# Routing for the second experts moved from a stage of its own into the steps of the attention ahead of it

## The chip, the cores and the metric

The kernel runs on one core of one Trainium2 chip. A time is the device time of one execution in microseconds (us); the figure for the kernel before is the median of three executions. One further execution was taken with the hardware profiler, and every row below is from that one. The engines are called PE or TensorE (matrix products), DVE or VectorE, ACT or ScalarE, POOL or GpSimd, and SP or SyncE, which issues transfers.

## The reference

The input x has 16 sequences of 512 rows of 256 numbers. Four blocks follow one another, each added to its input, except the last, which replaces it:

```
x = x + attention_a(layernorm(x))       # windowed, 16 heads of 16
x = x + experts(layernorm(x))           # top 1 of 16
x = x + attention_b(layernorm(x))       # causal, 16 heads, gated per head
x = x + experts(layernorm(x))           # the same experts' weights
```

The experts take each of the 8192 rows to one of 16:

```
gate = softmax(xr @ Wg); idx = argmax(gate); gates_s = gate[idx]
loc  = running count of rows that chose the same expert before this one
valid = loc < 512
h = relu(rows of expert e @ w1[e]);  out = h @ w2[e]
combined = out * gates_s * valid
```

So each row needs its normalised values, 16 logits, the place of their largest, the softmax's value there, and how many earlier rows chose the same expert. That last count runs through all rows in order. A row past an expert's 512th adds nothing.

## The kernel before

The kernel runs five stages one after another; each has its own buffers and semaphores, and a barrier of all engines closes each (line 80). In every stage each engine runs its own program, whose order is written out by hand, and semaphores tie the programs together.

1. `stage_a` (line 147): the first attention, a batch of 512 rows (four tiles of 128) at a time. The routing of the first experts is worked into it: `normalise2`, `turned2`, `logits`, `choose`, `settle_places`, `count`, and GpSimd's `scatter`, which writes each row (256 values, mean, deviation, gate and row number: 260 numbers, `PAY`) by an indirect transfer to its place in the table `rows` in DRAM. What follows its last batch is therefore the rest of a routing and no stage.
2. `stage_experts` "m" (line 848): per expert it loads 512 rows and the weights, normalises, turns, multiplies, and scatters the answers onto x.
3. `stage_b` (line 1524): the second attention. It is a pipeline over batches in steps k = 1 to 18 (`steps`, line 1634). In step k TensorE projects batch k, makes the scores of batch k-1 and the weighted sums of batch k-2, and finishes batch k-3 (`fin`: turning back the sums, output projection, and on VectorE the addition to the residual, line 2008, which SP then stores in x3). The 16 heads of a step stand in four groups of four. For each head TensorE makes the transposed scores (`weights`, line 2262, bank p_t) of the older batch, of which ScalarE takes the exponential (line 1871), and the scores (`scores`, line 2249, bank p_s) of the newer one, of which VectorE takes the maxima (`maxima`, line 2038; the reductions are line 2042). TensorE writes the next head's scores into a bank of p_s when VectorE has read the last ones out of it, and weights into p_t when ScalarE has. Behind each group TensorE makes the sums (line 2286) and VectorE copies them (line 2011). Behind the last group VectorE splits the maxima into three bf16 parts (lines 2031 to 2035, b_mpart), which TensorE turns at the start of the next step (line 2161). Steps 16, 17 and 18 lack the parts for which no batch is left.
4. `stage_moe` "n" (line 1037), the only stage that still routes by itself: it loads x3 in 8 chunks of 8 tiles, normalises, turns, makes the logits, chooses, counts, scatters 64 tiles of rows, copies x3 to the output, and then runs the second experts with the same loop as `stage_experts`. The first two experts' weights are loaded while it routes.

The expert loops are the same before and after the change, but for their line numbers. The lines in which VectorE works through a step of `stage_b` are, ahead of the heads, `ob` (line 1987), `projected` (1901, 1903), the weights' factor (2000), `values` (1909) and the residual additions (2008). ScalarE splits the projected queries ahead of the heads (`highs`, line 1804). GpSimd in a step places values and, at heads 12 and 13, adds value tiles (lines 1763 and 1764).

## Time and profile before

| | |
|---|---|
| median of three executions | 2693.42 us (2693.41 to 2694.45) |
| profiled execution, its own time | 2691.83 us |
| its span | 2690.1 us |
| PE busy | 2424.8 us (90%) |
| DVE busy | 1440.5 us (54%) |
| ACT busy | 955.4 us (36%) |
| POOL busy | 862.5 us (32%) |
| mean granted TensorE clock | 0.941 |
| chain that ended last: PE, by line | 19%, of it n_p_y L1459 8%, n_p_h L1450 8% |

A share of busy time is a mean over five stages with different limits: 90% on TensorE does not say that every stage waits for TensorE. In the profile's forty slices TensorE is at 9 nearly everywhere, and falls to 5 and 4 at the seams between stages, with its clock. The costliest line is VectorE's maxima of the second attention (L2042, 418.5 us in 1024 instructions), then ScalarE's exponentials there (L1871, 297.4 us). A view of rows names an instruction by engine, line, operation, output and inputs; at the end stands in brackets how long the engine was idle just before it, and what ended that.

### The profile page before, as it was taken

How to read it: one execution, taken by the hardware profiler on the slowest of the kernel's cores; microseconds unless marked ns; L12 is line 12 of the kernel's file. 1: busy time of each engine (PE TensorE's matmuls, PEld its weight loads, DVE VectorE, ACT ScalarE, POOL GpSimd, SP SyncE). 2: the span in 40 equal slices, each digit the busy share in tenths (PEclk: the TensorE clock that was granted, in tenths of full speed). 3: DMA queues.
4: the chain of work that ended last, by engine and by line, in shares of the span. 5: the costliest groups of instructions: out<-in, count | busy, mean ns of one | idle time of the engine just before them, and what ended most of it. 6: DMA issues, size and time to landing. Idle time of an engine off the chain costs nothing. (4 is left out here: it accounts for less than half of the span.)

```text
span 2690.1 us, 38378 instructions
## 1 busy us (share of the span) xinstructions
PE 2424.8 (90%) x14156; PEld 1549.4 (58%) x14156; DVE 1440.5 (54%) x3595; ACT 955.4 (36%) x1650; POOL 862.5 (32%) x906
## 2 busy tenths in 40 slices
PE   6999999569999995689999999999987749999998
PEld 3444444436666664356666666666654646666665
DVE  5899999612222224667667777667761542222221
ACT  4666665301011011145455555455443641101100
POOL 2567777711111111223343333342310361111111
PEclk9999999679999997689999999999998559999999
DMA  9001011132232225936756667656630922323221
GB/s 278 17 32 40 32 39 42 46 135 95 100 135 94 100 96 178 147 63 109 121 96 127 110 105 114 117 98 117 108 44 29 354 107 77 109 96 125 97 96 52
DMA packets 224182, 274.23 MB, mean 102 GB/s; under 512 B 20695, under 2 KB 203733, under 8 KB 224034
## 3 DMA queue, kind: packets, MB, share of 16 engines
q1 hardware_dynamic: 206806, 236.21, 36.7%
q0 software_dynamic: 12592, 33.26, 3.4%
q10 hardware_dynamic: 4636, 2.79, 0.4%
q8 instruction: 92, 1.51, 0.3%
q14 instruction: 56, 0.46, 0.1%
HBM read 180.04 MB, written 92.67 MB: 101 GB/s over the span
## 5 line engine op out<-in xcount | busy, mean ns | idle before, releaser
L2042 DVE TENSOR_REDUCE b_mneg<-b_p_s 128x1 f32<-128x512 f32 (+3 forms) x1024 | 418.5, 482 | 52.7 <-PE b_p_s L2259 51.7
L1871 ACT ACTIVATE b_pt<-b_p_t 128x512 f32<-128x512 f32 x448 | 297.4, 703 | 226.2 <-PE b_p_t L2271 226.2
L2258 PE MATMUL b_p_s<-b_ks,b_qs 96*128 96x512 bf16 (+3 forms) x1024 | 240.3, 310 | 13.5 <-issue 12.6
L2270 PE MATMUL b_p_t<-b_qs,b_ks 99*128 99x512 bf16 (+3 forms) x1024 | 234.3, 301 | 8.5 <-ACT b_pt L1871 7.2
L1008 PE MATMUL m_p_h<-m_xeT,m_w 128*128 128x512 f32 x512 | 224.4, 596 | 4.1 <-DMA m_w<-in_L_ffn_w 4.1
L1017 PE MATMUL m_p_y<-m_w,m_hT 128*128 128x256 f32 x1024 | 225.0, 380 | 1.5 <-issue 0.8
L1459 PE MATMUL n_p_y<-n_w,n_hT 128*128 128x256 f32 x1024 | 225.0, 380 | 1.5 <-issue 0.8
L1450 PE MATMUL n_p_h<-n_xeT,n_w 128*128 128x512 f32 x512 | 224.6, 597 | 0.9 <-DVE n_xeT L1344 0.9
L1017 PEld LDWEIGHTS m_p_y<-m_w,m_hT 128*128 128x128 f32 x1024 | 193.2, 190 | 30.9 <-issue 5.3
L1459 PEld LDWEIGHTS n_p_y<-n_w,n_hT 128*128 128x128 f32 x1024 | 193.2, 190 | 30.9 <-issue 5.2
L1169 POOL DMA_INDIRECT out_x<-n_ye,n_dest x64 | 63.0, 985 | 409.8 <-DVE n_ye L1359 403.1
L915 POOL DMA_INDIRECT x<-m_ye,m_dest x64 | 61.5, 961 | 412.2 <-DVE m_ye L969 412.2
L2259 PE MATMUL b_p_s<-b_mask_s,b_ident_b 128*128 128x128 bf16 x1024 | 192.0, 225 | 0.0
L2271 PE MATMUL b_p_t<-b_mask_t,b_ident_b 128*128 128x128 bf16 x1024 | 186.1, 220 | 0.0
L931 ACT ACTIVATE m_hT<-m_p_h 128x512 f32<-128x512 f32 x64 | 38.2, 597 | 371.8 <-PE m_p_h L1008 371.8
L2286 PE MATMUL b_p_p<-b_pt,b_vg 128*32 128x512 f32 (+3 forms) x2048 | 154.2, 441 | 17.2 <-ACT b_pt L1871 13.7
L1236 ACT ACTIVATE n_hT<-n_p_h 128x512 f32<-128x512 f32 x64 | 38.2, 597 | 368.8 <-PE n_p_h L1450 368.8
L1008 PEld LDWEIGHTS m_p_h<-m_xeT,m_w 128*128 128x128 f32 x512 | 98.0, 192 | 121.2 <-issue 115.9
L1450 PEld LDWEIGHTS n_p_h<-n_xeT,n_w 128*128 128x128 f32 x512 | 98.0, 192 | 118.2 <-issue 117.4
L1755 POOL COPY b_vg<-b_va 128x272 f32<-128x272 f32 x64 | 27.3, 427 | 403.8 <-PE b_p_p L2286 403.8
L2258 PEld LDWEIGHTS b_p_s<-b_ks,b_qs 96*128 96x128 bf16 x1024 | 101.7, 99 | 83.8 <-DVE b_mneg L2042 38.2
L2270 PEld LDWEIGHTS b_p_t<-b_qs,b_ks 99*128 99x128 bf16 x1024 | 99.9, 98 | 86.5 <-ACT b_pt L1871 32.1
(414 smaller groups left out, 4380.2 us busy)
## 6 DMA issues: line engine op xcount, KB each, us to landing
m_w<-in_L_ffn_w SPq DMA_DIRECT2D x32, 1024.0 KB, 8.4
n_w<-in_L_ffn_w SPq DMA_DIRECT2D x32, 1024.0 KB, 8.3
parts<-b_qp SPq DMA_DIRECT2D x16, 1536.0 KB, 6.0
b_qs<-parts SPq DMA_DIRECT2D x192, 128.0 KB, 4.7
b_ks<-parts SPq DMA_DIRECT2D x192, 128.0 KB, 7.3
b_xr<-x SPq DMA_DIRECT2D x17, 512.0 KB, 9.0
rows<-a_zero SPq DMA_DIRECT2D x16, 520.0 KB, 11.0
m_xe<-rows SPq DMA_DIRECT2D x16, 520.0 KB, 3.4
```

What stands on the lines that cost most here:

```text
L1008: last = mm(p_h[:, j % 2, :], w1_s[:, par, c, j * P:(j + 1) * P], xeT[:, c, :], start=c == 0, stop=c == DC - 1)
L1017: last = mm(p_y[:, c % 2, 0:D], hT[:, j, c * P:(c + 1) * P], w2_s[:, par, j, :], start=j == 0, stop=j == FC - 1)
L1169: dma = pool.indirect_dma_start(out[:, :], at, ye[:, par, c, :], None, bounds_check=N_TOK - 1, oob_is_err=False)
L1450: last = mm(p_h[:, j % 2, :], w1_s[:, par, c, j * P:(j + 1) * P], xeT[:, c, :], start=c == 0, stop=c == DC - 1)
L1459: last = mm(p_y[:, c % 2, 0:D], hT[:, j, c * P:(c + 1) * P], w2_s[:, par, j, :], start=j == 0, stop=j == FC - 1)
L1871: nc.scalar.activation(pt[:, g, lo:hi], scores, ACT.Exp).then_inc(exp_ev, 1)
L2042: red = lambda i, src: V.tensor_reduce(to(i), src, AX.X, ALU.max, negate=True)
L2258: mm(p_s[:, m, lo:hi], query(i), keys(i), start=True, stop=False, skip_group_check=True)
L2259: last = mm(p_s[:, m, hi - P:hi], ident_b[:, :], mask_s[:, :], start=False, stop=True, skip_group_check=True)
L2270: mm(p_t[:, bank, lo:lo + SEQ - j * P], key(j), queries(j), start=True, stop=False, skip_group_check=True)
L2271: last = mm(p_t[:, bank, lo:lo + P], ident_b[:, :], mask_t[:, :], start=False, stop=True, skip_group_check=True)
L2286: last = mm(p_p[g * GW:(g + 1) * GW, 0, b * P:SEQ], vg[:, b, g, :], pt[:, g, SPAN[b]:SPAN[b] + SEQ - b * P], start=b == 0, stop=b == BT - ...
```

## The change

The stage `stage_moe` goes, and with it x3. `stage_b` gets the gate weights, the table of row numbers, `rows` and the output; it writes the residual straight to the output, and routes batch r = k-4 in step k, so that there is a step 19. After it `stage_experts` "n" runs, as "m" does after `stage_a`. The residual rows stand in a ring of three batches `pay`, the normalised rows in `cx`, their transposes in `xT`; logits and counts use `p_p[:, 1]`.

The pieces of the routing hang behind single heads: on TensorE four transposes behind head 4 and four behind 6, the logits behind 8, the counts behind 13; on ScalarE one row's normalisation behind each of heads 0 to 3, copies of transposes behind 5 and 7, the exponential of the gates behind 11; on VectorE the choice behind 9, 10 and 11, the gate and the running count behind 12, the places behind 14. The statistics stand between the residual additions, the variances at the start of the step, and the scales ahead of the value copies. ScalarE takes the root ahead of `highs`, and then an exponential of one column. GpSimd scatters at the end of its step.

```diff
-def stage_moe(nc, name, x, wg, w1, w2, tok, rows, out, zero_rows, skip):
...
+PB = 3
...
-        xr = sb("xr", [P, BT, D])
+        pay = sb("pay", [P, PB, BT, PAY])
...
+        residual = lambda b: pay[:, b % PB, :, 0:D]
+        mean2 = lambda b: pay[:, b % PB, :, MEAN]
+        rstd2 = lambda b: pay[:, b % PB, :, RSTD]
+        routing = lambda b: [route[:, b % 2, i, :] for i in range(7)]
+        xs2, x2T = cx, xT
...
+        p_r = p_p[:, 1, 0:BT * EXPERTS]
...
+        live = lambda r: 0 <= r < BATCH
...
+            step(BATCH + 3, 1, proj=False, s=False, t=False, fin=False)
...
+                    wait(sp, scattered[(k - 3) % PB], 16 * BT * ((k - 3) // PB))
+                    sp.dma_start(residual(k - 3), x_v[:, bass.ds(BT * (k - 3), BT), :]).then_inc(xr_in, 16)
...
+            def scatter(r):
+                best, rden, idx, place, valid, at, miss = routing(r)
+                num = toks[:, BT * r:BT * r + BT]
+                row = pay[:, r % PB, :, :]
+                pool.wait_ge(placed, r + 1)
...
+                pool.tensor_copy(slot[:, BT * r:BT * r + BT], at).then_inc(routed, 1)
+                pool.wait_ge(routed, r + 1)
+                for i in range(BT):
+                    t = BT * r + i
+                    pool.indirect_dma_start(rows[:, :], bass.IndirectOffsetOnAxis(ap=slot[:, t:t + 1], axis=0), row[:, i, :], None).then_inc(scattered[r % PB], 16)
...
+                if live(k - 4):
+                    scatter(k - 4)
...
+            def deviation2(r):
+                act.wait_ge(var2, r + 1)
+                nc.scalar.activation(rstd2(r), tmp2[:, 0, :], ACT.Sqrt).then_inc(sd2, 1)
+                nc.scalar.activation(warm[:, :], ident[:, 0:1], ACT.Exp)
...
+                row = pay[:, r % PB, i, :]
+                last = nc.scalar.activation(xs2[:, i, :], row[:, 0:D], ACT.Identity, scale=row[:, RSTD:RSTD + 1], bias=shift2[:, i:i + 1])
...
+            def route_after(r, h):
+                if h < BT:
+                    normalise2(r, h)
+                if h == 5:
+                    turned2(r, 0)
+                if h == 7:
+                    turned2(r, 1)
+                if h == 11:
+                    gates(r)
...
+                if live(k - 4):
+                    deviation2(k - 4)
+                if proj:
                     highs(k)
...
+                            if live(k - 4):
+                                route_after(k - 4, GH * j + g)
...
+            def statistics2(r, i):
+                dve.wait_ge(o_ev, BT * r + i + 1)
+                ch.mark(V.bn_stats(bn2[:, i, :], residual(r)[:, i, :]))
+            def variances2(r):
+                ch.settle()
+                ln_stats(nc, ch, bn2, mean2(r), tmp2, var2)
+            def scales2(r):
+                dve.wait_ge(sd2, r + 1)
+                wait(dve, xs2_ok, r)
+                ch.then(V.reciprocal(rstd2(r), rstd2(r)))
+                V.scalar_tensor_tensor(shift2[:, :], mean2(r), -1.0, rstd2(r), ALU.mult, ALU.mult).then_inc(sh2, 1)
+            def choose_top(r):
+                best, rden, idx, place, valid, at, miss = routing(r)
+                dve.wait_ge(lg_ps, r + 1)
+                wait(dve, routed, r - 1)
+                ch.then(V.tensor_reduce(one(best), tiles_of(p_r), AX.X, ALU.max))
+                V.tensor_tensor(ex[:, :, :], tiles_of(p_r), by_tok(best), ALU.subtract).then_inc(ex_in, 1)
+                ch.mark(V.tensor_tensor(pick[:, :, :], tiles_of(p_r), by_tok(best), ALU.is_ge))
+            def choose_first(r):
+                best, rden, idx, place, valid, at, miss = routing(r)
+                ch.settle()
+                ch.then(V.scalar_tensor_tensor(pick[:, :, :], pick[:, :, :], -float(EXPERTS), by_exp, ALU.mult, ALU.add))
+                ch.mark(V.tensor_reduce(one(idx), pick[:, :, :], AX.X, ALU.min))
+            def choose_hot(r):
+                best, rden, idx, place, valid, at, miss = routing(r)
+                ch.settle()
+                ch.then(V.tensor_scalar(idx, idx, float(EXPERTS), None, ALU.add))
+                ch.then(V.tensor_tensor(hot[:, :, :], by_exp, by_tok(idx), ALU.is_equal))
+                V.tensor_copy(hot_b[:, :, :], hot[:, :, :]).then_inc(hot_ok, 1)
+            def settle_gate(r):
+                best, rden, idx, place, valid, at, miss = routing(r)
+                dve.wait_ge(ex_out, r + 1)
+                ch.mark(V.tensor_reduce(one(rden), ex[:, :, :], AX.X, ALU.add))
+                ch.then(V.tensor_reduce(one(seen[:, 1, :]), hot[:, :, :].rearrange("p t e -> p e t"), AX.X, ALU.add))
+                ch.mark(V.reciprocal(rden, rden))
+                ch.mark(V.tensor_tensor(seen[:, 0, :], seen[:, 0, :], seen[:, 1, :], ALU.add))
+            def settle_places(r):
+                best, rden, idx, place, valid, at, miss = routing(r)
+                ch.settle()
+                dve.wait_ge(cum_ps, r + 1)
+                ch.mark(V.tensor_tensor(loc[:, :, :], tiles_of(p_r), hot[:, :, :], ALU.mult))
+                V.tensor_copy(seen_b[:, :], seen[:, 0, :]).then_inc(seen_ok, 1)
+                ch.settle()
+                V.tensor_reduce(one(place), loc[:, :, :], AX.X, ALU.add).then_inc(placed, 1)
+            def route_after(r, h):
+                if h == 9:
+                    choose_top(r)
+                if h == 10:
+                    choose_first(r)
+                if h == 11:
+                    choose_hot(r)
+                if h == 12:
+                    settle_gate(r)
+                if h == 14:
+                    settle_places(r)
...
+                if live(k - 4):
+                    variances2(k - 4)
...
+                if live(k - 4):
+                    scales2(k - 4)
...
+                        x_t = residual(k - 3)[:, i, :]
                         V.tensor_tensor(x_t, p_p[:, i % 2, 0:D], x_t, ALU.add).then_inc(o_ev, 1)
+                        if i:
+                            statistics2(k - 3, i - 1)
+                    statistics2(k - 3, BT - 1)
...
+                        if live(k - 4):
+                            route_after(k - 4, h)
...
+            def turned2(r, c):
+                if c == 0:
+                    pe.wait_ge(xs2_ok, r + 1)
+                    pe.wait_ge(o_ev, BT * min(r + 2, BATCH))
+                    wait(pe, placed, r)
+                else:
+                    pe.wait_ge(xt2_ok, DC * r + c)
+                for i in range(BT):
+                    last = tr(p_p[:, 1, i * P:(i + 1) * P], xs2[:, i, c * P:(c + 1) * P], ident[:, :])
+                last.then_inc(xt2_ps, 1)
+            def logits2(r):
+                pe.wait_ge(xt2_ok, DC * r + DC)
+                for i in range(BT):
+                    for d in range(DC):
+                        last = mm(p_r[:, i * EXPERTS:(i + 1) * EXPERTS], x2T[:, d, i * P:(i + 1) * P], wg_s[:, d, :], start=d == 0, stop=d == DC - 1)
+                last.then_inc(lg_ps, 1)
+            def count(r):
+                pe.wait_ge(hot_ok, r + 1)
+                pe.wait_ge(seen_ok, r + 1)
+                to = lambda lo: p_r[:, lo * EXPERTS:BT * EXPERTS]
+                few = lambda n: hot_b[:, 0:n, :].rearrange("p t e -> p (t e)")
+                mm(to(0), before[:, :], few(BT), start=True, stop=False, skip_group_check=True)
+                for i in range(1, BT):
+                    mm(to(i), ones_b[:, :], few(BT - i), start=False, stop=False, skip_group_check=True)
+                mm(to(0), ones_b[:, :], seen_b[:, :].unsqueeze(1).to_broadcast([P, BT, EXPERTS]), start=False, stop=True, skip_group_check=True).then_inc(cum_ps, 1)
+            def route_after(r, h):
+                if h == 4:
+                    turned2(r, 0)
+                if h == 6:
+                    turned2(r, 1)
+                if h == 8:
+                    logits2(r)
+                if h == 13:
+                    count(r)
...
+                    for h in range(HEADS):
+                        route_after(k - 4, h)
...
-    stage_b(nc, x2[0:N_TOK, :], *b, parts, x3)
-    stage_moe(nc, "n", x3, *ffn, tok, rows, rows_of(out), zero_rows=False, skip=True)
+        stage_b(nc, x2[0:N_TOK, :], *b, parts, wg, tok, rows, rows_of(out), taken, spare)
+        stage_experts(nc, "n", w1, w2, rows, rows_of(out), taken, spare, skip=True)
```

The rows below are VectorE's program in a step with all heads, from the third group's first maxima on; before first. L2042 are the maxima, x16 a whole group.

```order
L2042 TENSOR_REDUCE b_mneg<-b_p_s 128x1 x16
L2011 COPY b_oT<-b_p_p 128x512
L2042 TENSOR_REDUCE b_mneg<-b_p_s 128x1 x16
L2031 CAST b_mpart<-b_mneg 128x64
L2032 TENSOR_TENSOR b_mrest<-b_mneg,b_mpart 128x64
```

Nothing stands there between one head's maxima and the next. After the change, VectorE's third group (L1778 are the maxima, L1751 the copy of the sums):

```order
L1778 TENSOR_REDUCE b_mneg<-b_p_s 128x1 x8
L1667 TENSOR_REDUCE b_route<-b_p_p 128x4
L1668 TENSOR_TENSOR b_ex<-b_p_p,b_route 128x64
L1669 TENSOR_TENSOR b_pick<-b_p_p,b_route 128x64
L1778 TENSOR_REDUCE b_mneg<-b_p_s 128x1 x4
L1674 SCALAR_TENSOR_TENSOR b_pick<-b_pick,b_table 128x64
L1675 TENSOR_REDUCE b_route<-b_pick 128x4
L1778 TENSOR_REDUCE b_mneg<-b_p_s 128x1 x4
L1680 TENSOR_SCALAR b_route<-b_route 128x4
L1681 TENSOR_TENSOR b_hot<-b_table,b_route 128x64
L1682 CAST b_hot_b<-b_hot 128x64
L1751 COPY b_oT<-b_p_p 128x512
```

The choice of the expert thus stands in three pieces between the third group's maxima and ahead of the copy. The next fence goes on from there with VectorE's fourth group after the change, which before is L2042 x16 and then L2031:

```order
L1778 TENSOR_REDUCE b_mneg<-b_p_s 128x1 x4
L1687 TENSOR_REDUCE b_route<-b_ex 128x4
L1688 TENSOR_REDUCE b_seen<-b_hot 128x16
L1689 RECIPROCAL b_route<-b_route 128x4
L1690 TENSOR_TENSOR b_seen<-b_seen 128x16
L1778 TENSOR_REDUCE b_mneg<-b_p_s 128x1 x8
L1696 TENSOR_TENSOR b_loc<-b_p_p,b_hot 128x64
L1697 CAST b_seen_b<-b_seen 128x16
L1699 TENSOR_REDUCE b_route<-b_loc 128x4
L1778 TENSOR_REDUCE b_mneg<-b_p_s 128x1 x4
L1767 CAST b_mpart<-b_mneg 128x64
```

The fourth group's maxima fall into three pieces, with seven operations between them, and the split of the maxima still follows the last piece.

On TensorE, behind head 8 of the same step after the change, the logits stand between the last scores of one head (L2046, L2047) and the first weights of the next (L2058); before, L2259 and L2270 of the two heads follow one another.

```order
L2046 MATMUL b_p_s<-b_ks,b_qs 128x256
L2047 MATMUL b_p_s<-b_mask_s,b_ident_b 128x128
L1912 MATMUL b_p_p<-b_wg,b_xT 128x16 x8
L2058 MATMUL b_p_t<-b_qs,b_ks 128x512
L2059 MATMUL b_p_t<-b_mask_t,b_ident_b 128x128
```

So TensorE's eight products of the logits come in where the scores of the next head came.

## Rows read from the trace of the kernel before

**Rows 1.** Windows: us, busy (instructions) by PE, PEld, DVE, ACT, POOL; PEclk; DMA; GB/s.

```profile
2083.11:2220.16 137.05, 78.10 (x466) 74.09 (x466) 69.95 (x325) 71.20 (x111) 65.87 (x72) 0.57 0.65 228
1639.00:1696.30 57.30, 56.55 (x487) 37.55 (x486) 39.84 (x93) 29.21 (x45) 19.77 (x12) 1.00 0.65 112
```

**Rows 2.** Timeline, first expert product: start, us, engine, line, instruction, count, [idle <- releaser].

```profile
2220.16 2.90 PE L1450 MATMUL n_p_h<-n_xeT,n_w 128*128 128x512 f32 x3 [0.87 <-DVE n_xeT L1344]
```

**Rows 3.** Timeline, VectorE in the step of the second window and the next.

```profile
1640.00 6.50 DVE L2042 TENSOR_REDUCE b_mneg<-b_p_s 128x1 f32<-128x512 f32 x16 [0.64 <-PE b_p_s L2259]
1647.91 0.69 DVE L2011 COPY b_oT<-b_p_p 128x512 f32<-128x512 f32 x1 [1.41 <-PE b_p_p L2286]
...
1674.67 0.19 DVE L2035 CAST b_mpart<-b_mrest 128x64 bf16<-128x64 f32 x1
...
1676.65 1.25 DVE L1987 TENSOR_TENSOR b_ob<-b_p_s,b_suf 128x272 f32<-128x272 f32 x3 [0.89 <-PE b_p_s L2173]
...
1694.25 0.42 DVE L2008 TENSOR_TENSOR b_xr<-b_p_p,b_xr 128x256 f32<-128x256 f32 x1 [0.48 <-PE b_p_p L2220]
```

**Rows 4.** Timeline, TensorE in that step, and logits of the first attention.

```profile
448.54 1.85 PE L753 MATMUL a_p_o<-a_wg,a_x2T 128*128 128x16 f32 x16
...
1645.49 2.36 PE L2286 MATMUL b_p_p<-b_pt,b_vg 128*32 128x512 f32 x32 [0.19 <-ACT b_pt L1871]
...
1674.95 0.29 PE L2161 MATMUL b_p_p<-b_ident_b,b_mpart 128*128 128x128 bf16 x2
...
1688.02 1.04 PE L2193 MATMUL b_p_s<-b_ident,b_cx 128*128 128x128 f32 x8
```

**Rows 5.** Timeline, ScalarE in that step.

```profile
1640.79 1.37 ACT L1871 ACTIVATE b_pt<-b_p_t 128x512 f32<-128x512 f32 x2 [0.21 <-PE b_p_t L2271]
1642.41 1.33 ACT L1871 ACTIVATE b_pt<-b_p_t 128x512 f32<-128x512 f32 x2 [0.25 <-PE b_p_t L2271]
...
1685.55 1.90 ACT L1804 CAST b_qp<-b_qf 128x2048 bf16<-128x2048 f32 x1 [6.42 <-DVE b_qf L1903]
```

**Rows 6.** Timeline, routing of the first attention's last two batches, all engines.

```profile
519.01 0.75 DVE L565 BATCH_NORM_STATS2 a_bn<-a_pay 128x6 f32<-128x256 f32 x2
519.79 0.17 DVE L102 TENSOR_TENSOR a_ln<-a_bn 128x4 f32<-128x4 f32 x1
...
522.46 2.06 ACT L407 ACTIVATE a_xs<-a_pay,a_ln 128x256 f32<-128x256 f32 x4
...
525.48 1.95 PE L660 MATMUL a_p_w<-a_ident,a_xs 128*128 128x128 f32 x8
...
529.07 3.57 PE L753 MATMUL a_p_o<-a_wg,a_x2T 128*128 128x16 f32 x16 [1.14 <-DVE a_route L593]
...
532.68 0.22 DVE L573 TENSOR_REDUCE a_route<-a_p_o 128x4 f32<-128x64 f32 x1 [3.75 <-PE a_p_o L753]
...
533.84 0.19 DVE L578 TENSOR_SCALAR a_route<-a_route 128x4 f32<-128x4 f32 x1
...
534.51 0.20 DVE L586 TENSOR_REDUCE a_route<-a_ex 128x4 f32<-128x64 f32 x1
...
535.65 0.22 DVE L593 TENSOR_REDUCE a_route<-a_loc 128x4 f32<-128x64 f32 x1
...
537.90 0.25 POOL L300 TENSOR_SCALAR a_route<-a_route 128x4 f32<-128x4 f32 x1
```

**Rows 7.** Timeline, the start of the first experts.

```profile
561.03 0.59 ACT L926 COPY m_xeT<-m_p_x 128x512 f32<-128x512 f32 x1 [27.58 <-PE m_p_x L998]
...
565.11 1.22 PE L1008 MATMUL m_p_h<-m_xeT,m_w 128*128 128x512 f32 x1 [4.11 <-DMA m_w<-in_L_ffn_w]
```

**Rows 8.** Line 80 by engine: duration in ns min/median/max, first and last start us.

```profile
L80 POOLq DRAIN  x4: 2455/5946/6373, 547.5 to 2682.9; - x4
```

**Rows 9.** Two lines over the whole span: duration in ns min/median/max, first and last start us.

```profile
L589 DVE TENSOR_TENSOR a_seen<-a_seen x16: 175/696/712, 154.3 to 535.1; 128x16 f32<-128x16 f32 x16
...
L1763 POOL TENSOR_TENSOR b_vs<-b_va x16: 754/772/779, 1114.2 to 2009.0; 128x272 f32<-128x272 f32 x16
```

More of the change, by code:

```diff
@@ L1519, with stage_b @@
 UNSCALED = 2
+PB = 3
 GW = P // GH
 WIDTH = 1280
-def stage_b(nc, x, wq, bq, wk, bk, wv, bv, wo, bo, pw1, pb1, pw2, pb2, sw1, sb1, sw2, sb2, parts, out):
+def stage_b(nc, x, wq, bq, wk, bk, wv, bv, wo, bo, pw1, pb1, pw2, pb2, sw1, sb1, sw2, sb2, parts, wg, tok, rows, out, taken, spare):
     x_v = x.rearrange("(t p) n -> p t n", p=P)
@@ L1718, in _ @@
             ch = Chain(pool, pch)
-            for a, v in ((ident, 0.0), (ident_b, 0.0), (ones_b, 1.0), (ones, 1.0), (after, 1.0), (mask_s, 0.0), (mask_t, 0.0), (bias3, 0.0)):
+            for a, v in ((ident, 0.0), (ident_b, 0.0), (ones_b, 1.0), (ones, 1.0), (after, 1.0), (before, 1.0), (mask_s, 0.0), (mask_t, 0.0), (bias3, 0.0)):
                 ch.mark(pool.memset(a[:, :], v))
@@ L1764, in step @@
                     pool.tensor_tensor(vs[:, 0, :, :], va[:, 1 - par, 1, :, :], vs[:, 1, :, :], ALU.add).then_inc(vs_ok, 1)
+                if live(k - 4):
+                    scatter(k - 4)
             steps(step, True)
+            for i in range(PB):
+                pool.wait_ge(scattered[i], 16 * BT * len(range(i, BATCH, PB)))
         @block.scalar
@@ L1988, in step @@
                     dve.wait_ge(back_ev, BT * (k - 2))
+                    wait(dve, xt2_ps, DC * (k - 4))
                     ch.then(V.reciprocal(rd[:, :, :].unsqueeze(3), ob[:, :, :, HD:VW]))
@@ L2051, in _ @@
             steps(step, False)
+            dve.wait_ge(cum_ps, BATCH + 1)
+            ch.then(V.tensor_tensor(seen[:, 0, :], p_p[:, 1, 0:EXPERTS], first_row, ALU.add))
+            ch.mark(V.tensor_tensor(taken[:, :, :], places, seen[:, 0, :].unsqueeze(2).to_broadcast([P, EXPERTS, ET]), ALU.is_lt))
+            ch.then(V.tensor_scalar(spare[:, 0, :, :], places, float(N_TOK), None, ALU.add))
+            ch.then(V.tensor_tensor(spare[:, 1, :, :], spare[:, 0, :, :], taken[:, :, :], ALU.mult))
+            ch.then(V.tensor_tensor(spare[:, 0, :, :], spare[:, 0, :, :], spare[:, 1, :, :], ALU.subtract))
         @block.tensor
@@ L2153, in _, with turned2 @@
             pe.sem_inc(ot_ok, 1)
+            def turned2(r, c):
+                if c == 0:
[31 more added lines that the diff above has]
+                    count(r)
             def step(k, par, proj=True, s=True, t=True, fin=True):
                 half = k // 2
+                if t or fin:
+                    wait(pe, placed, k - 4)
                 if t:
@@ L2234, in step @@
                 if not (s or t):
+                    for h in range(HEADS):
+                        route_after(k - 4, h)
                     return
@@ L2245, in step @@
                             policy[GH * j + g]()
+                        if live(k - 4):
+                            route_after(k - 4, GH * j + g)
                     if t:
@@ L2290, in _ @@
             steps(step, False)
+            pe.wait_ge(seen_ok, BATCH + 1)
+            pe.wait_ge(placed, BATCH)
+            mm(p_p[:, 1, 0:EXPERTS], ones_b[:, :], seen_b[:, :], start=True, stop=True).then_inc(cum_ps, 1)
 def build(nc, x, a, b, ffn, tables, out):
```

470 lines of the change are left out of this document (70 added, 400 removed).

## The prediction

> **What bounds the kernel now.** I read the table of windows first, because the change takes work out of one place and puts it into another, and the two must be priced apart [rows 1]. The first window is the stretch that the removed stage fills, from the end of the last residual addition of the second attention to the first product of the second experts [rows 2]: 137.05 us in which no engine is busy for more than 78.10, at a granted clock of 0.57, so TensorE runs there partly at 1.2 and partly at 2.4 GHz. Nothing sets this stretch but a chain of waits. The second window is one step of the second attention: 57.30 us, TensorE busy for 56.55, clock 1.00. There TensorE sets the end.
>
> Then the timeline of one such step, engine by engine, to see who else is near the end. The 16 heads come in four groups of four. VectorE's 16 maxima of a group take 6.50 us in one piece without a wait [rows 3]: they run in step with TensorE's scores, one writing a bank that the other has just read. VectorE then has 1.41 us idle ahead of the copy of the sums. After the last group the split maxima end at 1674.86 and TensorE takes them up at 1674.95: 0.09 us to spare [rows 3, 4]. ScalarE's exponentials of a head take 1.37 of the 1.62 us between one head and the next (1640.79 to 1642.41), a gap of 0.25 [rows 5], and TensorE's sums wait 0.19 for the last of them [rows 4]. So three engines run close to one pace inside the heads, and only between the groups and around the projections do VectorE and ScalarE have room: 0.89 us of VectorE ahead of the first context addition [rows 3], 6.42 us of ScalarE ahead of the split of the queries [rows 5].
>
> The first attention already has its routing inside its steps, and what follows its last batch is the nearest model of the new boundary [rows 6 to 8].
>
> **What goes and what comes in its place.** All 137.05 us go. In their place stands what the last two batches leave over, in series, since step 18 routes batch 14 after its own output and step 19 routes batch 15 alone. From the first attention's last batch [rows 6, 7]:
> - Batch 14 from transposes to place: transposes 1.95 (8 at half speed), two copies of 128x512 at 0.59, logits 3.57, VectorE from 532.68 to 535.87 = 3.19. That is 9.89; with some 0.3 for the count and the hand-overs, an estimate, 10.2.
> - Batch 15's variances, deviation, scales and four rows: 519.79 to 524.52 (522.46 + 2.06) = 4.7.
> - Batch 15's own chain: 10.2 again.
> - GpSimd's eleven small operations, the scatter, the end of the stage and the experts' start: 537.90 to 565.11 = 27.2. In it lie GpSimd's drain, 5.95 us in the median (2.46 to 6.37) [rows 8], and the 4.11 us in which the first product waits for its weights, which the removed stage had fetched ahead and the new one cannot.
>
> Together 52.3, a gain of 84.7. Were the clock full there, transposes and logits would take 1.04 and 1.85 [rows 4], in the two chains 5.3 less; were the drain the shortest, 3.5 less; the longest costs 0.4. I keep 84.7, since the rows of the model are at the lower clock.
>
> **What each of the 13 steps with all its heads pays** (steps 4 to 16, batches 0 to 12).
> - TensorE, the bound: a run of eight transposes shows 1.04, of which the last 0.16 or so lie under the next instruction, so 0.88 (an estimate); 8 logits products of two instructions 1.85, less 0.07 likewise, 1.78; five count products about 0.2, an estimate from the two small ones in 0.29 [rows 4]. Sum 2.86, all of it on the path.
> - ScalarE, first group: a row costs 2.06/4 = 0.515 [rows 6]. Three of the four stand ahead of the group's last exponential: 1.55, against four gaps of 0.25, leaves 0.55 that the sums wait longer. The two copies in the second group lie beside the 0.88 of the transposes and the gap of the sums; the gates' exponential stands at the end of the third. The two table loads and the root stand in the 6.42 us: nothing. If that cover were gone they would cost ScalarE some 2 us.
> - VectorE, third group: behind heads 9 and 10 five operations, 532.68 to 533.84 = 1.16 [rows 6]. The logits have let VectorE catch up just before. Its reserve is between nothing and one head's maxima (6.50/4 = 1.63); I take half, 0.81, so 0.35 is left. Behind head 11 three more, 533.84 to 534.51, fall into the 1.41 us: nothing.
> - VectorE, fourth group: four operations behind head 12 and three behind head 14, 534.51 to 535.87 = 1.36. GpSimd's two additions of 0.77 run at that time [rows 9], and the same small addition of VectorE that takes 0.175 us at best took 0.696 in the median of the first attention, where GpSimd was at work: 0.52 more. Of the 1.88 go the 0.09 to spare and the 0.2 of the count already charged: 1.59. Here no idle time behind swallows it, as the split maxima follow at once.
> - VectorE's two scales ahead of the value copies: 2 x 0.17 = 0.34 at most, nothing at least; 0.22 taken. The four row statistics (0.375 each, half of 0.75 [rows 6]) stand in gaps of 0.48 and more between the residual additions [rows 3], the seven variance operations (519.79 to 520.6, an estimate of 0.12 each) in the 0.89.
> - The scatter's four transfers stand at the end of GpSimd's step, behind its value sums, and the residual load that waits on them comes two steps later: nothing. The gate weights and the table are two transfers more at the start: nothing to 0.5.
>
> A step pays 2.86 + 0.55 + 0.35 + 1.59 + 0.22 = 5.57, thirteen 72.4. Step 17, which has weights but no maxima, pays 2.7 (TensorE's 2.86 less a little slack), the variances of steps 16 to 18 0.7, the start 0.5: 3.9, all three estimates.
>
> The sum against the profiled execution of 2691.83: -84.7 + 72.4 + 3.9 = -8.4, or 2683.4. The median lies 1.59 above that execution, so 2685.0.
>
> The gain is a chain that can be read from a twin; the price is thirteen times a small number. At (84.7 - 3.9)/13 = 6.2 us a step nothing is left. The bounds of the step are 2.86 and 7.8 (below).
>
> **A rule against it.** The one row that has VectorE and GpSimd at work together is the small addition, 0.696 against 0.175 [rows 9]. The Trainium skill, page "SBUF — State Buffer", section "Who interferes with whom", says that a VectorE operation with two SBUF inputs contends with a GpSimd operation that reads SBUF, and that whichever comes second is blocked until the other is through. The fourfold row agrees with a block and not with a mild slowing. By that rule this change would end as the second rival below.
>
> **The rivals.**
> First, the room is larger than I think: VectorE's and ScalarE's additions all disappear in the idle time of the group ends, and only TensorE's 2.86 count. For it: VectorE is busy for 39.84 of 57.30 and ScalarE for 29.21 [rows 1]. Against it: the idle time lies behind the groups, not within, and the last group has 0.09. -84.7 + 13 x 2.86 + 3.9 = -43.6: 2649.8.
>
> Second, the small addition behind head 12 waits for GpSimd's additions whole, 0.77 for one or 1.54 for both, in place of 0.52. A step then pays 5.82 to 6.59: 2688.3 to 2698.3, which is no change. For it: the operations meet in every step, and GpSimd's run back to back. Against it: the median row of 0.696 came to less.
>
> Third, slower: the three engines run so close that nothing put between the heads is absorbed anywhere. Its place is the chain from score to maximum to the next score, and the wait of the sums on the exponentials. Then the full sums count: 2.86 + 1.55 + 1.16 + 1.88 + 0.34 = 7.79 a step, 101.3; -84.7 + 101.3 + 3.9 = +20.5: 2713.9. It decides from 6.2 us a step, and is measurable from 6.6. For it: the 6.50 us of maxima without a gap, and 0.09 us at the end. Against it: 1.41 us idle at three of four group ends, where delays can be caught up.
>
> **How the numbers follow.** Forecast (a step at 5.2 to 6.0, 2680 to 2691) 0.45; first rival, with what lies between it and the forecast, 0.10; second 0.15; third, with all else that is slower, 0.26; other ways to end at no change 0.04. A measurement of this kernel tells about 0.2%, 5.4 us, from no change; that is a step at 5.8 on one side and 6.6 on the other. Of the forecast 0.05 falls within. Faster: 0.40 + 0.10 = 0.50; same: 0.05 + 0.15 + 0.04 = 0.24; slower 0.26. The range runs from 2664, some way into the first rival, to 2716, just above the third's sum; the likeliest's own is 2680 to 2691.
>
> **What would show it.** The window from the last residual addition to the first expert product should be about 52 us. A step with all heads should be 62.9 us, TensorE busy for about 59.4 of it. The sums of the first group should wait half a microsecond longer for the exponentials; the operations behind head 12 should hold one of about 0.7 us; TensorE should wait some 1.6 us for the split maxima. A step above 63.5 with idle TensorE inside the heads is the third rival; one below 61 the first. If the boundary is not 47 to 56 us, the model of the first attention was wrong.

## The result and the profile after

The changed kernel takes 2657.65 us in the median of four runs (2656.89 to 2664.39), the kernel before 2693.41 (2687.95 to 2694.45): a ratio of 0.9877, with a 95% interval of 0.9856 to 0.9898. It is faster by some 36 us. The forecast was 2685.0, and 2657.65 lies below the range, so the prediction was wrong in size, though not in sign.

The first two lines of the page of the changed kernel; the profiled execution took 2656.89 us.

```profile
span 2654.9 us, 38514 instructions
PE 2405.9 (91%) x14164; PEld 1525.6 (57%) x14164; DVE 1453.6 (55%) x3731; ACT 972.2 (37%) x1716; POOL 908.3 (34%) x1078
```

The span is 35.2 us shorter. Where that comes from is read in two windows, as ahead of the prediction. Of the changed kernel (columns as in [rows 1]): the stretch from the last residual addition to the first expert product, and the twelve steps 4 to 15, from the first context addition of one to that of the step after them.

```profile
2134.34:2184.59 50.25, 12.24 (x67) 10.08 (x67) 10.07 (x52) 8.38 (x15) 12.83 (x32) 0.54 0.30 107
1271.10:2007.90 736.80, 718.98 (x6151) 483.67 (x6149) 533.41 (x1440) 412.48 (x669) 317.09 (x308) 1.00 0.60 111
```

The same twelve steps of the kernel before:

```profile
1275.80:1962.98 687.18, 677.48 (x5802) 449.34 (x5801) 477.51 (x1104) 348.00 (x536) 237.31 (x133) 1.00 0.64 111
```

The stretch of 137.05 us [rows 1] is now 50.25: 86.8 less, where 84.7 was forecast. The twelve steps took 687.18, or 57.27 each, and take 736.80, or 61.40 each: 4.13 us a step, where 5.57 was forecast. Steps 16 and 17 together, counted in the same way, went from 106.99 to 113.31, 6.3 more (1.5 in step 16, 4.8 in step 17); and all that lies ahead of step 3 was over 4.7 us sooner. -86.8 + 49.6 + 6.3 - 4.7 = -35.6, the difference of the spans to 0.4.

The boundary in the timeline of the changed kernel, all engines:

```profile
2133.92 0.42 DVE L1745 TENSOR_TENSOR b_pay<-b_p_p,b_pay 128x256 f32<-128x256 f32 x1 [0.22 <-PE b_p_p L2004]
...
2137.08 2.26 PE L1912 MATMUL b_p_p<-b_wg,b_xT 128*128 128x16 f32 x16 [0.68 <-ACT b_xT L1475]
...
2142.06 0.22 DVE L1699 TENSOR_REDUCE b_route<-b_loc 128x4 f32<-128x64 f32 x1
...
2144.72 2.06 ACT L1469 ACTIVATE b_cx<-b_pay,b_shift 128x256 f32<-128x256 f32 x4
...
2150.41 3.59 PE L1912 MATMUL b_p_p<-b_wg,b_xT 128*128 128x16 f32 x16 [0.68 <-ACT b_xT L1475]
...
2156.72 0.22 DVE L1699 TENSOR_REDUCE b_route<-b_loc 128x4 f32<-128x64 f32 x1
2157.03 0.23 POOL L1331 TENSOR_SCALAR b_route<-b_route 128x4 f32<-128x4 f32 x1 [6.74 <-DVE b_route L1699]
...
2184.59 16.56 PE L1008 MATMUL n_p_h<-n_xeT,n_w 128*128 128x512 f32 x32 [4.58 <-DMA n_w<-in_L_ffn_w]
```

They are the twin's pieces in the twin's order [rows 6, 7]. Batch 14 from the last addition to its places: 2134.34 to 2142.28 = 7.9, where 10.2 was forecast, because its transposes and logits (2.26) still ran partly at the higher clock: the granted clock was 0.77 there, and 0.50 in batch 15's chain. Batch 15 up to its normalised rows: 4.6 (4.7 forecast). Its chain, 2146.83 to 2156.94: 10.1 (10.2). From GpSimd's first operation to the first product: 27.6 (27.2).

Now a step. VectorE behind heads 12 to 15, in the changed kernel:

```profile
1690.62 1.69 DVE L1778 TENSOR_REDUCE b_mneg<-b_p_s 128x1 f32<-128x512 f32 x4 [0.45 <-PE b_p_s L2047]
1692.22 0.21 DVE L1687 TENSOR_REDUCE b_route<-b_ex 128x4 f32<-128x64 f32 x1
...
1692.73 0.14 DVE L1690 TENSOR_TENSOR b_seen<-b_seen 128x16 f32<-128x16 f32 x1
1692.79 3.27 DVE L1778 TENSOR_REDUCE b_mneg<-b_p_s 128x1 f32<-128x512 f32 x8
1695.98 0.21 DVE L1696 TENSOR_TENSOR b_loc<-b_p_p,b_hot 128x64 f32<-128x64 f32 x1
...
1696.36 1.67 DVE L1778 TENSOR_REDUCE b_mneg<-b_p_s 128x1 f32<-128x512 f32 x4
```

The four operations behind head 12 take 0.57 us from start to start (1692.22 to 1692.79) and the three behind head 14 0.38 (1695.98 to 1696.36). The small addition took 0.14, not 0.70. GpSimd at the same time:

```profile
1692.01 0.77 POOL L1375 TENSOR_TENSOR b_vs<-b_va 128x272 f32<-128x272 f32 x1
1692.86 0.77 POOL L1376 TENSOR_TENSOR b_vs<-b_va,b_vs 128x272 f32<-128x272 f32 x1
```

GpSimd's first addition ends at 1692.78 and its second begins at 1692.86; VectorE's addition, 1692.73 to 1692.87, lies around the gap between them. It is not held up: at 2141.62, with no GpSimd operation beside it, it takes 0.14 too. The same holds in all thirteen steps 4 to 16 (0.14 or 0.15 in each).

This table gives a step by its parts, each from the start of one VectorE row to that of the next (first context addition; first maxima of each group; the next step's first context addition). The columns of the later kernels are explained below.

| part of the step, us | before | after | norms ahead | group earlier |
|---|---|---|---|---|
| up to the first maxima | 20.61 | 20.75 | 20.61 | 20.61 |
| group of heads 0 to 3 | 9.06 | 9.30 | 9.06 | 9.89 |
| heads 4 to 7 | 9.05 | 9.89 | 9.89 | 11.03 |
| heads 8 to 11 | 9.06 | 11.02 | 11.03 | 9.15 |
| heads 12 to 15 and the step's end | 9.48 | 10.46 | 10.47 | 9.54 |
| sum | 57.26 | 61.42 | 61.06 | 60.22 |

So the added 4.16 us of this step are 0.14 + 0.24 + 0.84 + 1.96 + 0.98, where the forecast had 0.22, 0.55, 0.88, 2.13 and 1.79.

### The profile page after: what moved, and what is told of

It reads as the page before. It is cut to its first block and busy times, and to the rows that moved or that the text cites. A ratio compares the mean times of both kernels' runs of the same rounds, so it can differ in the third digit from the quotient of the medians.

```text
span 2654.9 us, 38514 instructions
## 1 busy us (share of the span) xinstructions
PE 2405.9 (91%) x14164; PEld 1525.6 (57%) x14164; DVE 1453.6 (55%) x3731; ACT 972.2 (37%) x1716; POOL 908.3 (34%) x1078
## 5 line engine op out<-in xcount | busy, mean ns | idle before, releaser
L1778 DVE TENSOR_REDUCE b_mneg<-b_p_s 128x1 f32<-128x512 f32 (+3 forms) x1024 | 426.7, 482 | 69.5 <-PE b_p_s L2047 68.5
L2046 PE MATMUL b_p_s<-b_ks,b_qs 96*128 96x512 bf16 (+3 forms) x1024 | 239.5, 307 | 18.7 <-issue 10.7
L2058 PE MATMUL b_p_t<-b_qs,b_ks 99*128 99x512 bf16 (+3 forms) x1024 | 237.4, 303 | 6.5 <-ACT b_pt L1527 5.2
L2047 PE MATMUL b_p_s<-b_mask_s,b_ident_b 128*128 128x128 bf16 x1024 | 190.1, 223 | 0.0
L1367 POOL COPY b_vg<-b_va 128x272 f32<-128x272 f32 x64 | 27.2, 425 | 427.1 <-PE b_p_p L2074 427.1
L2046 PEld LDWEIGHTS b_p_s<-b_ks,b_qs 96*128 96x128 bf16 x1024 | 101.4, 99 | 92.1 <-DVE b_mneg L1778 39.7
L2058 PEld LDWEIGHTS b_p_t<-b_qs,b_ks 99*128 99x128 bf16 x1024 | 101.6, 99 | 83.9 <-ACT b_pt L1527 27.0
```

The source lines that it names most:

```text
L1778: red = lambda i, src: V.tensor_reduce(to(i), src, AX.X, ALU.max, negate=True)
L2046: mm(p_s[:, m, lo:hi], query(i), keys(i), start=True, stop=False, skip_group_check=True)
L2047: last = mm(p_s[:, m, hi - P:hi], ident_b[:, :], mask_s[:, :], start=False, stop=True, skip_group_check=True)
L2058: mm(p_t[:, bank, lo:lo + SEQ - j * P], key(j), queries(j), start=True, stop=False, skip_group_check=True)
```

## The experiments

Single executions of this kernel differ by several us, at places that are named further down; the mean of the twelve steps 4 to 15 hardly does (60.25 in each of four profiles of the kernels with one order of the routing). The first kernels are therefore read by their twelve steps 4 to 15, in the same window as above, and not by their whole time.

**TensorE's share.** Is TensorE's routing work on the path, or beside it? Fifteen of the sixteen instructions of the logits are left out.

```diff
-                for i in range(BT):
-                    for d in range(DC):
-                        last = mm(p_r[:, i * EXPERTS:(i + 1) * EXPERTS], ...
+                mm(p_r[:, 0:EXPERTS], x2T[:, 0, 0:P], wg_s[:, 0, :], start=True, stop=True).then_inc(lg_ps, 1)
```

> The changed kernel with one of the sixteen instructions of the logits left in each step, the other fifteen left out; so it computes no real choice of experts. Read is the length of a step with all heads, 61.43 us in the changed kernel. Theory: TensorE's routing work stands on the path in full, so a step falls by 15/16 of 1.78, to about 59.8. Rival: the wait of VectorE and ScalarE sets the step and TensorE's additions lie beside it; then a step falls by less than 0.8, to 60.6 or more.

```profile
1276.18:1994.30 718.12, 700.27 (x5983) 464.92 (x5981) 533.67 (x1441) 412.49 (x669) 317.14 (x308) 1.00 0.60 114
```

718.12/12 = 59.84: a step loses 1.56 of the 1.67 us. The logits stand on the path nearly in full; the rival is out. So the price was not overestimated there. The loss is all in heads 8 to 11: they take 9.46, still 0.40 above the kernel before. Less the one instruction of the logits that is left, an estimate of 0.1, some 0.3 remains for VectorE's work in that group.

**The lock, made to bite.** The four operations behind head 12 are put ahead of its maxima.

```diff
-                if h == 12:
-                    settle_gate(r)
...
+                        if h == 12 and live(k - 4):
+                            settle_gate(k - 4)
                         if s:
                             maxima(k, par, h)
```

> The changed kernel with the four operations behind head 12 on VectorE put ahead of head 12's maxima, so that they meet another operation of GpSimd (the multiplication that takes 2.08 us) and not the end of a short one. Theory of the lock: the small addition with two inputs in SBUF then waits until that operation is through, 0.7 to 1.2 us in place of its 0.14, and a step gets longer by 0.5 to 1.2 us. Rival: VectorE and GpSimd do not hold each other up here, the addition stays at 0.14 to 0.2 us and the step at 61.4 within 0.2.

The window of its steps, then VectorE and GpSimd at that place:

```profile
1278.73:2027.22 748.49, 720.66 (x6151) 483.71 (x6149) 550.00 (x1440) 413.08 (x669) 317.20 (x308) 1.00 0.58 109
...
1704.10 1.49 DVE L1690 TENSOR_TENSOR b_seen<-b_seen 128x16 f32<-128x16 f32 x1
1705.51 5.00 DVE L1778 TENSOR_REDUCE b_mneg<-b_p_s 128x1 f32<-128x512 f32 x12
...
1703.47 2.09 POOL L1370 TENSOR_TENSOR b_suf<-b_suf,b_wm 128x1088 f32<-128x1088 f32 x1
```

The addition now takes 1.49 us and ends at 1705.59; GpSimd's multiplication, which began first, ends at 1705.56. A step takes 62.37, 0.97 more. VectorE waited for the whole rest of GpSimd's operation. The step lies in the range of the theory; the addition was held longer than the 0.7 to 1.2 us expected.

**The phase.** If the 0.14 us of the changed kernel is a matter of where the addition falls, a delay of some tenths should bring the wait back. The first try was one small copy ahead of the addition.

```diff
                 ch.mark(V.reciprocal(rden, rden))
+                ch.mark(V.tensor_copy(valid, best))
                 ch.mark(V.tensor_tensor(seen[:, 0, :], seen[:, 0, :], seen[:, 1, :], ALU.add))
```

> The changed kernel with one more small copy of VectorE (128x4, some 0.1 to 0.2 us) between the reciprocal and the small addition behind head 12; everything else as it is. In the changed kernel that addition ends within 0.1 us of the end of one of GpSimd's additions and just ahead of the next. Theory of the lock and its phase: the addition now comes when the next one of GpSimd's runs (0.77 us), waits until it is through, and takes 0.6 to 0.9 us; a step gets longer by 0.6 to 0.9 us, to 62.0 to 62.3. Rival: the 0.14 us of the changed kernel had nothing to do with timing; the step gets longer by the copy alone, at most 0.2.

```profile
1273.61:2011.40 737.79, 719.93 (x6151) 483.69 (x6149) 534.45 (x1453) 412.48 (x669) 317.14 (x308) 1.00 0.60 111
...
1695.76 0.17 DVE L1691 TENSOR_TENSOR b_seen<-b_seen 128x16 f32<-128x16 f32 x1
```

The step went to 61.48, 0.08 more, which is what the rival said, and the addition took 0.17, as it does in this kernel with no GpSimd operation beside it (at 2141.51). But against GpSimd's pair it had moved by 0.05 us only: it starts just as the first addition ends (1694.99 + 0.77 = 1695.76), and still meets the gap. So this run does not tell the theories apart. The next two kernels use three reductions of 64 numbers a row, once ahead of the addition and once behind it, so that the work added is the same and only the addition's place differs.

```diff
                 ch.mark(V.reciprocal(rden, rden))
+                for i in range(3):
+                    ch.mark(V.tensor_reduce(pick[:, :, i:i + 1], hot[:, :, :], AX.X, ALU.add))
                 ch.mark(V.tensor_tensor(seen[:, 0, :], seen[:, 0, :], seen[:, 1, :], ALU.add))
```

> The one extra copy moved the small addition by only 0.05 us against GpSimd's additions, too little to meet the second one. Here three more reductions of VectorE (64 numbers a row, one input) stand between the reciprocal and the small addition behind head 12, some 0.4 us in all. Theory of the lock and its phase: the addition now comes in the middle of GpSimd's second addition of 0.77 us and takes 0.4 to 0.8 us in place of 0.14, so a step gets longer by the three reductions and 0.3 to 0.6 us more: 62.1 to 62.5. Rival: no lock here; by the reductions alone, as in the next kernel.

> The same three reductions of VectorE behind the small addition instead of ahead of it, so that the addition keeps its place against GpSimd's. Theory: the addition stays at 0.14 us and the step gets longer by the reductions alone, since nothing in the last group absorbs VectorE's work: 0.35 to 0.5 us, 61.8 to 61.95. Rival, if the last group has room after all: less than 0.2 us.

With the reductions ahead:

```profile
1281.29:2027.74 746.45, 720.31 (x6150) 483.67 (x6149) 543.26 (x1477) 412.71 (x669) 317.15 (x308) 1.00 0.59 110
...
1708.12 0.58 DVE L1692 TENSOR_TENSOR b_seen<-b_seen 128x16 f32<-128x16 f32 x1
...
1707.90 0.77 POOL L1376 TENSOR_TENSOR b_vs<-b_va,b_vs 128x272 f32<-128x272 f32 x1
```

With the reductions behind:

```profile
1277.06:2018.45 741.39, 720.25 (x6151) 483.85 (x6149) 538.29 (x1476) 412.51 (x669) 317.02 (x308) 1.00 0.60 111
...
1701.01 0.14 DVE L1690 TENSOR_TENSOR b_seen<-b_seen 128x16 f32<-128x16 f32 x1
1701.07 0.47 DVE L1692 TENSOR_REDUCE b_pick<-b_hot 128x4 f32<-128x64 f32 x3
```

Behind: the addition takes 0.14, the reductions 0.39 from start to start, and a step 61.78, 0.38 more. So what VectorE does in the last group is paid in full. Ahead: the addition starts while GpSimd's second one runs, ends 0.03 after it (1708.70 and 1708.67), and takes 0.58; a step takes 62.20, another 0.42. So the addition is held while GpSimd's operation runs, and whether that costs anything is settled by tenths of a microsecond.

**The prologue and the first group.** The four normalisations go ahead of the split of the queries, into a buffer of their own.

```diff
-        xs2, x2T = cx, xT
+        xs2, x2T = sb("xs2", [P, BT, D]), xT
...
-                if h < BT:
-                    normalise2(r, h)
...
                 if proj:
+                    if live(k - 4):
+                        for i in range(BT):
+                            normalise2(k - 4, i)
                     highs(k)
...
+                    if j == 2 and live(k - 4):
+                        scales2(k - 4)
```

> The changed kernel with the four normalisations of ScalarE out of heads 0 to 3 and ahead of the split of the queries, into a buffer of their own, and VectorE's two scales between the second and the third projection. Theory: the first group gives back its 0.24 and the prologue up to 0.14, a step of 61.0 to 61.2 us. Rival, by the step of the prediction that set 0.55 for the norms: 60.7 to 60.9. Second rival: ScalarE is now late for the split, and the step does not get shorter.

The window, and ScalarE at the place where they went:

```profile
1270.32:2002.83 732.51, 716.00 (x6150) 483.22 (x6149) 533.00 (x1440) 419.50 (x669) 316.18 (x308) 1.00 0.59 112
...
1643.70 2.07 ACT L1468 ACTIVATE b_xs<-b_pay,b_shift 128x256 f32<-128x256 f32 x4 [1.30 <-DVE b_shift L1666]
1645.78 1.90 ACT L1423 CAST b_qp<-b_qf 128x2048 bf16<-128x2048 f32 x1
```

A step takes 61.04, 0.36 less: the 0.24 of the first group and the 0.14 of the prologue go (the table's third column). The gap ahead of the split holds two table loads and the four rows. The rows end at 1645.77, just as the last piece that the split waits for (VectorE's, at 1645.74), and 1.30 us of ScalarE's idle time is left ahead of them, in which they wait for the scales.

**The last group freed.** On top of that, every piece of the routing is hung one group earlier, and the gate and the places stand together behind head 11.

```diff
-                if h == 9:
+                if h == 5:
                     choose_top(r)
...
-                if h == 12:
-                    settle_gate(r)
-                if h == 14:
-                    settle_places(r)
+                if h == 11:
+                    settle_gate(r)
+                    settle_places(r)
```

> As the last one, and all pieces of the routing one group of heads earlier: transposes behind heads 0 and 2, logits behind 4, choice behind 5 to 7, count behind 9, and the gate and the places together behind head 11, where VectorE is idle ahead of the copy of the sums. The last group is free of routing. Theory: what the last group pays in VectorE, some 0.8 to 0.95 us, goes, with the 0.24 of the first group; a step of 60.2 to 60.6, the whole kernel at 2645 to 2650. Rival: the operations only move the delay to the third group's sums, and the step stays at 61.2 to 61.5, the kernel at 2655 to 2659.

The window of its steps, then VectorE in the third and the fourth group of one:

```profile
1275.32:1998.30 722.98, 712.86 (x6151) 483.71 (x6149) 549.58 (x1440) 419.91 (x669) 307.21 (x310) 1.00 0.59 113
...
1799.00 6.61 DVE L1781 TENSOR_REDUCE b_mneg<-b_p_s 128x1 f32<-128x512 f32 x16 [0.44 <-PE b_p_s L2050]
...
1806.46 0.22 DVE L1704 TENSOR_REDUCE b_route<-b_loc 128x4 f32<-128x64 f32 x1
1807.00 0.69 DVE L1754 COPY b_oT<-b_p_p 128x512 f32<-128x512 f32 x1 [0.32 <-PE b_p_p L2077]
1808.15 6.50 DVE L1781 TENSOR_REDUCE b_mneg<-b_p_s 128x1 f32<-128x512 f32 x16 [0.46 <-PE b_p_s L2050]
```

The seven operations now stand in the idle time ahead of the copy of the sums, and 0.32 us of it is still left. The last group's maxima are one piece again, as before the change. A step takes 60.25, which is 2.98 above the kernel before, against the 2.86 that TensorE's own work was priced at. Heads 8 to 11 are only 0.09 longer than before the change, with the count in them, so the rival, that the delay only moves to the third group, is out. The kernel takes 2642.26 us (2640.54 to 2644.58), a ratio of 0.9806 (0.9786 to 0.9827): the interval lies wholly below that of the change, and the time below the 2645 to 2650 expected.

**The experts' first loads.** In both stages of experts the first product waits for its weights: 4.34 us and 4.37 us in the kernel with the routing one group earlier. Rows and weights of the first expert go ahead of those of the second, and the first weight matrix gets a semaphore of its own.

```diff
             for par in range(2):
                 tokens_in(par, par)
-            for par in range(2):
                 weights_in(par, par)
...
-                pe.wait_ge(w_in[par], 32 * half + 32)
+                pe.wait_ge(w1_in[par], 16 * half + 16)
```

> The kernel with the routing one group earlier, and in both stages of experts the loads in the order rows, weights of the first expert and then of the second, with a semaphore of its own for the first weight matrix, so that the first product waits for 1.5 MB in place of 3. Theory: the wait of the first product for its weights (4.4 us at the second, 4.1 at the first experts) shrinks to nothing or 0.5, as the turned rows are there 3.8 us before the weights are; 6 to 8 us in all, the kernel at 2634 to 2637. Rival: the transfers of all these loads share the engines of the queues, so that the order of issue changes little; less than 3 us.

The first products of both stages:

```profile
559.91 16.30 PE L1007 MATMUL m_p_h<-m_xeT,m_w 128*128 128x512 f32 x32 [0.88 <-DVE m_xeT L953]
...
2162.23 15.57 PE L1007 MATMUL n_p_h<-n_xeT,n_w 128*128 128x512 f32 x32 [0.88 <-DVE n_xeT L953]
```

Both now wait for the copy of the turned rows, and come 7.72 us after the issue of the rows, where the kernel without this edit had 11.14 and 11.22. The median was 2637.97 (ratio 0.9799, 0.9783 to 0.9815), a little above the 2634 to 2637 expected and 4.3 below the last kernel, on another chip; so the two were run once more on one chip.

> The kernel with the routing one group earlier, once more, on one chip with the next, so that the two are compared without the scatter between chips: 2640 to 2645.

> The same with the loads reordered, on the same chip. In the profiles the first products came 3.4 and 3.5 us sooner. Theory: both stand on the path, so the median is 6 to 7 us below that of the kernel beside it. Rival: what is saved there is lost to later loads, as the second expert's rows now come behind the first one's weights; less than 3 us.

2642.28 (0.9807, 0.9794 to 0.9821) and 2637.07 (0.9793, 0.9780 to 0.9806). The medians are 5.2 apart, between what the theory and its rival said, and the intervals overlap by a little. In this pair's profiles the first products come 7.69 and 7.70 us after the issue of the rows, against 10.40 and 10.62: 5.6 sooner in all and not 6.9, as the wait without the edit is itself not the same in every run. So the medians are in keeping with the whole of it being gained, but too close to their scatter to show it. It is the fastest version with the whole routing that was run.

## Why the prediction was wrong

The prediction adds a gain, the boundary, and a price, the steps. The gain was right. The step that failed is the price: what VectorE's and ScalarE's work costs in a step. It makes 21 of the 27 us by which the time was missed.

*The boundary* was right: 84.7 forecast, 86.8 measured, with three of its four pieces within 0.4 us. The piece that missed was batch 14's chain, taken at the lower clock that the first attention's routing shows; the stated bound for a full clock covered it.

*The step* was where it failed: 5.57 forecast, 4.13 measured; over the thirteen steps 72.4 against 51.1 (49.6 for twelve and 1.5 for step 16). By its terms:
- TensorE's 2.86 held: the part with the transposes grew by 0.84 (0.88 forecast), and the logits cost 1.56 of 1.67 when left out. The count was not measured by itself.
- The fourth group's 1.59 was the worst term. With the 0.2 of the count it stood at 1.79, and 0.98 was measured. Two things were wrong in it. The 1.36 for seven operations was taken in the first attention, from the first one's start to the last one's end; in the step they took 0.57 + 0.38 = 0.95, up to the start of what follows. The new order has fewer waits of one operation on another, which may be the reason; no run tests that by itself. And the 0.52 for GpSimd was charged as a mean, where it is a wait that depends on the place in the step: here nothing, 0.42 a step with three reductions ahead, 0.97 ahead of the maxima. That VectorE's work there is exposed in full was right (0.38 for 0.39).
- The first group's 0.55 was 0.24, so that more of the four rows fitted in beside the exponentials than their gaps of 0.25 suggested. The scales' 0.22 was at most 0.14. The third group's 0.35 was nearly right: 0.2 by 1.96 less the 1.78 of the logits, 0.3 by the run without them.

*Step 16* was counted as one of the thirteen, and paid 1.5, where the others paid 4.13. Before the change it waited for the load of its residual rows:

```profile
1975.19 0.76 DVE L2008 TENSOR_TENSOR b_xr<-b_p_p,b_xr 128x256 f32<-128x256 f32 x2 [8.55 <-DMA b_xr<-x]
```

In step 15 the like wait is 4.70, for TensorE. The prediction left that wait out. In the changed kernel's profile the same addition waited 4.68 for TensorE and not for the transfer, so the wait that went covers part of the price; no run tests this by itself.

*The rest* was put at 3.9, of it 2.7 for step 17. That step took 4.8 more in the profiles, before and after:

```profile
2017.13:2069.97 52.84, 38.34 (x317) 21.90 (x315) 8.06 (x15) 23.46 (x38) 3.32 (x4) 0.94 0.10 32
2063.54:2121.21 57.67, 45.07 (x345) 27.38 (x344) 14.57 (x44) 29.91 (x51) 12.82 (x23) 0.85 0.14 44
```

The granted clock was 0.85 there against 0.94, and among the changed kernels step 17 takes 52.1 to 57.7 us, so one profile does not give its price. The start came 4.7 us sooner in the profile, which is not shown to be an effect of the change: in ten profiles of kernels with the same start, the first context addition fell between 1211.3 and 1222.3 us, and at 1216.82 in the kernel before. Much of that scatter is there before the second attention begins. The first product of the first experts, up to which these ten kernels are the same, came at 562.45 in the one with the norms ahead and at 569.23 in the one with the gate ahead:

```profile
562.45 16.71 PE L1008 MATMUL m_p_h<-m_xeT,m_w 128*128 128x512 f32 x32 [3.43 <-DMA m_w<-in_L_ffn_w]
...
569.23 15.50 PE L1008 MATMUL m_p_h<-m_xeT,m_w 128*128 128x512 f32 x32 [4.91 <-DMA m_w<-in_L_ffn_w]
```

What makes it vary is not shown. Another such place is step 16, 55.4 to 60.9 us among the changed kernels; in the longest, its residual addition waited 6.61 us for the transfer, and in seven of their eleven profiles it was a transfer that ended this wait. So some 5 us of the 36 may be chance of these runs, which the spread of the kernel before (2687.95 to 2694.45) also says. 0.2% as the mark of no change was too fine for a single profile.

*The rivals.* The measured time falls to the first, which was given what lies between its 2649.8 and the forecast, at a chance of 0.10. Its reason holds in part: ahead of the heads, in the first group and in the third, most of what VectorE and ScalarE do was absorbed; in the last group it was not. Its end is reached by the kernel with the routing one group earlier, at 2.98 a step. The second had the right mechanism and the wrong phase. The Trainium skill, page "SBUF — State Buffer", section "Who interferes with whom", says that the engine which comes second is blocked for the whole operation of the other; the 1.49 us that end 0.03 us after GpSimd's multiplication agree. The same reading was open in the trace before, where the small addition of the first attention ends when the second of two GpSimd operations does, at 154.96 and 154.93:

```profile
152.44 2.49 POOL L284 TENSOR_TENSOR a_pv<-a_pv 128x512 f32<-128x512 f32 x2 [2.95 <-ACT a_pv L386]
...
154.26 0.70 DVE L589 TENSOR_TENSOR a_seen<-a_seen 128x16 f32<-128x16 f32 x1
```

Eleven of the sixteen rows whose median is 0.696 [rows 9] lie between 0.695 and 0.712. That was the sign of such a phase, and not of a rate that carries over to another place. The third rival decided from 6.2 us a step and is out in this kernel; for the last group alone it was right.

## What to carry to other kernels

Work that is added to a pipelined loop is priced by the place where it stands: in the idle time that the trace shows ahead of an instruction that waits for another engine it costs nothing until it is full, and in a stretch that runs without a gap into the loop's end it costs its full length. So look for the gap first (here ahead of the copy of the sums and ahead of the split of the queries) and hang the work there; putting the normalisations ahead of the split, and the scales ahead of the third projection, gave back 0.36 us a step, and moving the pieces by one group, with the last seven ahead of the copy, 0.79 more. Where VectorE adds two operands from SBUF, read what GpSimd does at that very time, and take neither the worst case nor the mean, but the place.

## What the runs showed of the hardware that was not expected

An addition of 128x16 on VectorE took 0.58 or 1.49 us where a GpSimd operation was running, each time until 0.03 us after the end of that operation, and 0.14 when it met a gap of 0.08 us between two of them. The changed kernel itself shows both: 0.14 in steps 4 to 16, and 1.48 in step 17, where GpSimd's multiplication, which ends at 2112.51, runs beside the addition, which ends at 2112.55.

```profile
2111.07 1.48 DVE L1690 TENSOR_TENSOR b_seen<-b_seen 128x16 f32<-128x16 f32 x1
...
2110.44 2.07 POOL L1370 TENSOR_TENSOR b_suf<-b_suf,b_wm 128x1088 f32<-128x1088 f32 x1
```

In the kernel with the routing one group earlier the same showed elsewhere: the context's multiplication of 128x1024 takes 2.5 us in place of 1.22, as GpSimd now works at that time, and costs nothing there: the time up to the first maxima is 20.61 as before. It also shows the other way round. In the changed kernel the same multiplication starts at 1641.96, ahead of the fourth transfer of GpSimd's scatter, and this takes 1.90 us, where the third takes 0.96; in the kernel with the routing one group earlier, where the transfers no longer meet it, the fourth takes 0.96 as well.

```profile
1640.85 0.96 POOL L1345 DMA_INDIRECT rows<-b_pay,b_slot  x1 [0.30 <-issue]
1642.12 1.90 POOL L1345 DMA_INDIRECT rows<-b_pay,b_slot  x1 [0.30 <-issue]
```
